# Node attention in a decoder kernel: keys of all groups projected in the routing block, stored to DRAM and loaded back to the nodes' rows

## The chip, the cores and the metric

The kernel runs on one core of one Trainium2 chip. The metric is device time of one execution in microseconds (us). A core has a matrix engine (TensorE, in the profile PE, with PEld for its weight loads), a vector engine (VectorE, DVE), a scalar engine (ScalarE, ACT), GpSimd (POOL) and SyncE (SP), which here only issues transfers (DMAs). Each engine works through its own instructions in order; they meet at semaphores. SBUF is the on-chip memory of 128 partitions, PSUM the one that TensorE writes into, in banks of 512 float32 columns; DRAM is off the core.

## The reference, cut to what matters

A decoder of four layers, each with an attention, a cross attention and a feed-forward part; x has 4 batches of 256 rows and 128 features. The change lies in the first of the twelve parts, an attention in which every row and head chooses two of four nodes. A row has, in each node, its own position among the rows that chose that node, and queries and keys are rotated by that position.

```python
# B, N, D, H, KV, K_NODES, TOP_K = 4, 256, 64, 16, 4, 4, 2 ;  G = H // KV
q = (x @ wq).reshape(B, N, H, D).transpose(0, 2, 1, 3)
k = (x @ wk).reshape(B, N, KV, D).transpose(0, 2, 1, 3)
v = (x @ wv).reshape(B, N, KV, D).transpose(0, 2, 1, 3)
k = jnp.repeat(k, G, axis=1)
logits = (x @ wr).reshape(B, N, H, K_NODES).transpose(0, 2, 1, 3)
tk_vals, tk_idx = jax.lax.top_k(logits, TOP_K)
...
for n in range(K_NODES):
    p = pos[..., n]
    c = cos_c[p]
    s = sin_c[p]
    qr = q * c + _rotate_half(q) * s
    kr = k * c + _rotate_half(k) * s
    scores = jnp.einsum('bhid,bhjd->bhij', qr, kr) * SCALE
    ...
```

Four key groups serve sixteen heads, four heads each. The keys before rotation are the same for all nodes, heads of a group and need only x and wk.

## The kernel before, in words

All twelve parts run on one core, one after another, each as a few blocks; at the end of a block all engines meet. Before the first part, `first_loads` brings the transposed input `XT` and the weights for values and routing; the remaining weights of all early parts are issued by SP at the start of the routing block (`load_rest`): first the columns of wk, then a long list of bulk loads.

The first part (`l0_attn`, L599) has four blocks. `l0_attn_route` (L624) makes the routing logits and values on TensorE, the choice of nodes on VectorE. `l0_attn_turn_routes` (L709) transposes the routes. `l0_attn_heads` (L757) is the attention: 64 steps, s = 4h + b, for head h and batch b. Then the output is projected (L474).

In `l0_attn_heads` the 128 partitions hold 4 nodes of 32 frequencies each, and the two halves of a key or query (64 features) stand side by side as `a` = 0, 1. To have the keys in this layout, the weights `wk` stand in the pack four times over, once per node (`heads_by_half`), and each group's keys are projected in four chunks (two halves of the features by two halves of the 1024 rows) of 128 x 512. `project_k` (L886) is the product, `copy_k` (L983) the copy by ScalarE into `k_both`, a tile in the free tail of `large_weights`, with the factor 1/8. The chunks of group 0 come before the first step. Those of group g + 1 come one each in the last four steps of group g, so in steps 12 to 15, 28 to 31 and 44 to 47. They use the one PSUM bank `projected`, which the queries use too: `free_place` lets each product wait until the one before it in that bank was taken (queries by VectorE, keys by ScalarE).

In each step, the engines do, each in the order of its own loop:

- TensorE: `score(s + 1)` (mask products L914 and L919, then L926), `weigh(s - 2)` (L945, L947), `turn(s - 1)` (L936), the key chunk if there is one (L892), `project_q(s + 3)` (L900).
- ScalarE: exponents (L1017), the first scaling (L1027), `copy_out(s - 2)` (L1040), `copy_turned(s - 1)` (L1034), the key chunk (L988), then at b = 0 the sines of the next head (L1008, L1009), at b = 1 `turns` of the head after the next (L999, from the positions that SP loaded), at b = 3 `fold` (L1004).
- VectorE: the maxima (L1107), the rotation of the query of step s + 2 (L1089 to L1096), shares, then that query times the choices, `q_slots` (L1101), and the sum of both choices (L1120).
- GpSimd: `rotate_k(s)` (L1141 to L1155), up to two steps ahead, since its result has two places; it waits for the key copies of its group, the sines of the head and the scores of step s - 2. At b = 0 and 1 it also reduces the turns of the next head (L1159, L1162).
- SP: per head, in this order, positions (L837, four DMAs), choices (L844, four DMAs), query weights (L830), masks (L851, L853), each behind a wait for the place that it overwrites. At the start it first stores the routes to DRAM (L857 to L859) and waits for that before it loads the choices of head 0.

## Time and profile before

| | us |
|---|---|
| timed runs, median of 3 | 1800.94 (1800.65 to 1803.33) |
| the profiled execution | 1800.34 |
| its span, first to last instruction | 1798.5 |
| busy in the span: PE, PEld, DVE, ACT, POOL | 1347.0, 1029.5, 1041.5, 745.1, 450.6 |

The profile is one execution, taken by the hardware profiler. Busy times say how long an engine worked, not what set the end; the timeline (start, duration, engine, line, operation, tiles written <- read, shapes, count; in brackets the idle time before it and what ended that) and the waits show this. "Granted clock" is the share of TensorE's full 2.4 GHz that it was given. An instruction marked SPq is the issue of a DMA, not its transfer.

### The profile page before, as it was taken

Reading aid. Unit: us, or ns where it says so; the run is one execution under the profiler, and the core shown is the slowest. Engines: PE = TensorE matmul, PEld = TensorE weight load, DVE = VectorE, ACT = ScalarE, POOL = GpSimd, SP = SyncE. Lnnn points to the kernel's source line nnn. Section 1 sums busy time; section 2 is a strip of 40 time slices with the busy share of each in tenths; the row PEclk is TensorE's granted clock in tenths of the full one; section 3 lists DMA queues with packets and bytes.
Section 4 is the critical chain, followed back from the end, with each engine's and each line's share of the span. In section 5 each row is a group of like instructions: output and inputs, shape, how many; then the busy total and the mean of one; then the engine's idle time right before and its main releaser. Section 6 shows DMA issues by size and latency. Waiting matters only on the chain. (4 is left out here: it accounts for less than half of the span.)

```text
span 1798.5 us, 24939 instructions
## 1 busy us (share of the span) xinstructions
PE 1347.0 (75%) x8843; PEld 1029.5 (57%) x8843; DVE 1041.5 (58%) x2283; ACT 745.1 (41%) x1635; POOL 450.6 (25%) x428
## 2 busy tenths in 40 slices
PE   5898888888776897774674984857845967968785
PEld 3676667677644564561452973645633764744663
DVE  4787777777445576214556536444355738636744
ACT  4577767867222564232231222004213325535441
POOL 2787877787111000110100311010001000000000
PEclk7999898999877899796786996869977988989897
DMA  7011111110010100440001520000020002000100
GB/s 237 27 40 44 37 29 44 36 31 17 1 61 1 36 1 1 130 136 0 1 14 59 173 79 1 1 0 1 1 93 0 1 1 45 2 1 6 40 1 12
DMA packets 30554, 64.73 MB, mean 36 GB/s; under 512 B 5536, under 2 KB 16928, under 8 KB 29920
## 3 DMA queue, kind: packets, MB, share of 16 engines
q1 hardware_dynamic: 29408, 60.91, 10.8%
q0 software_dynamic: 1024, 2.23, 0.5%
q8 instruction: 72, 1.18, 0.3%
q14 instruction: 50, 0.41, 0.1%
HBM read 54.94 MB, written 4.13 MB: 33 GB/s over the span
## 5 line engine op out<-in xcount | busy, mean ns | idle before, releaser
L188 POOL TENSOR_TENSOR rstd<-spread,minus_half 128x4 f32<-128x4 f32 x36 | 36.8, 1023 | 969.0 <-DVE spread L170 969.0
L926 PE MATMUL l0h_scores<-l0h_k_rot,l0h_q_slots 128*128 128x128 f32 (+1 forms) x1024 | 205.6, 351 | 0.0
L926 PEld LDWEIGHTS l0h_scores<-l0h_k_rot,l0h_q_slots 128*128 128x128 f32 x1024 | 171.7, 211 | 14.0
L1017 ACT ACTIVATE l0h_scores<-l0h_scores,l0h_top 128x128 f32<-128x128 f32 (+1 forms) x256 | 100.9, 395 | 13.2 <-DVE l0h_top L1107 13.0
L1152 POOL TENSOR_TENSOR l0h_k_part<-large_weights,l0h_sines 128x512 f32<-128x512 f32 x64 | 81.2, 1269 | 71.1 <-PE l0h_scores L926 34.1
L900 PE MATMUL l0h_projected<-XT,l0h_wq 128*128 128x256 f32 x256 | 70.7, 401 | 19.1 <-ACT large_weights L988 16.4
L1153 POOL TENSOR_TENSOR l0h_k_rot<-large_weights,l0h_cosines 128x512 f32<-128x512 f32 x64 | 81.0, 1266 | 0.0
L1101 DVE TENSOR_TENSOR l0h_q_slots<-l0h_q_rot,l0h_chosen 128x1024 f32<-128x1024 f32 x64 | 78.3, 1224 | 0.5 <-issue 0.3
L1477 ACT ACTIVATE l0n_probs<-l0n_scores,l0n_top 128x256 f32<-128x256 f32 x128 | 53.9, 483 | 38.9 <-DVE l0n_top L1508 38.8
L1027 ACT ACTIVATE l0h_probs<-l0h_scores,l0h_share 128x128 f32<-128x128 f32 (+1 forms) x128 | 46.9, 417 | 55.8 <-DVE l0h_share L1114 55.8
L1107 DVE TENSOR_REDUCE l0h_top<-l0h_scores 128x2 f32<-128x256 f32 (+1 forms) x128 | 65.1, 546 | 6.2 <-PE l0h_scores L926 6.1
L900 PEld LDWEIGHTS l0h_projected<-XT,l0h_wq 128*128 128x128 f32 x256 | 45.2, 196 | 35.1 <-ACT large_weights L988 27.1
L1089 DVE TENSOR_TENSOR l0h_q_part<-l0h_projected,l0h_sines 128x512 f32<-128x512 f32 x64 | 43.9, 686 | 35.1 <-PE l0h_projected L900 35.1
L914 PE MATMUL l0h_scores<-l0h_key_masks,l0h_query_picks 4*128 4x128 bf16 (+1 forms) x256 | 26.9, 260 | 38.9 <-DVE l0h_probs L1120 38.9
L1159 POOL TENSOR_SCALAR l0h_sines<-l0h_cosines 128x1024 f32<-128x1024 f32 x14 | 50.8, 3632 | 17.3 <-ACT l0h_cosines L999 17.3
L1017 ACT ACTIVATION_READ_ACCUMULATOR l0h_scores<-l0h_scores,l0h_top 128x1 f32 x256 | 53.1, 207 | 0.0
L1154 POOL TENSOR_TENSOR l0h_k_rot<-l0h_k_rot,l0h_k_part 128x256 f32<-128x256 f32 x64 | 46.5, 726 | 5.0
L1120 DVE SCALAR_TENSOR_TENSOR l0h_probs<-l0h_scores,l0h_share,l0h_probs 128x128 f32<-128x128 f32 (+1 forms) x128 | 47.1, 408 | 0.9 <-ACT l0h_probs L1027 0.9
L2154 POOL DMA_INDIRECT l1e_rows<-l1f_rows,l1e_token_int x16 | 25.6, 1602 | 86.5 <-DVE l1e_token_int L2264 85.9
L1155 POOL TENSOR_TENSOR l0h_k_rot<-l0h_k_rot,l0h_k_part 128x256 f32<-128x256 f32 x64 | 46.5, 727 | 0.0
L1508 DVE TENSOR_REDUCE l0n_top<-l0n_scores 128x4 f32<-128x1024 f32 x32 | 39.1, 1223 | 10.7 <-PE l0n_scores L1429 10.5
L1113 DVE RECIPROCAL l0h_scores<-l0h_total 128x4 f32<-128x4 f32 x64 | 11.5, 180 | 56.9 <-ACT l0h_scores L1017 56.1
(769 smaller groups left out, 3608.7 us busy)
## 6 DMA issues: line engine op xcount, KB each, us to landing
l1e_experts<-in_l_experts SPq DMA_DIRECT2D x16, 768.0 KB, 4.4
l0e_experts<-in_l_experts SPq DMA_DIRECT2D x15, 578.0 KB, 4.5
l0h_chosen<-l0h_chosen_dram SPq DMA_DIRECT2D x64, 128.0 KB, 2.9
small_weights<-in_w_l_ffn SPq DMA_DIRECT2D x1, 4016.0 KB, 13.1
l0h_pos<-l0h_pos_dram SPq DMA_DIRECT2D x56, 64.0 KB, 2.0
large_weights<-in_w_l_xattn SPq DMA_DIRECT2D x1, 2632.0 KB, 9.2
l3f_late<-l3f_values SPq DMA_DIRECT2D x2, 1040.0 KB, 7.0
l0h_wq<-in_l_wq SPq DMA_DIRECT2D x16, 128.0 KB, 2.9
```

Of the source, the lines that this page charges most:

```text
L900: mm = nc.tensor.matmul(out[:, part * S:(part + 1) * S], wq[:, h % 2, part * P:(part + 1) * P], k.XT[:, b * S:(b + 1) * S], start=True, st ...
L926: mm = nc.tensor.matmul(at[:, slot], q_slots[:, s % 2, slot, part, i * P:(i + 1) * P], k_rot[:, s % 2, part, 0:KEYS[i][1]], start=False, s ...
L1017: last = nc.scalar.activation(one, one, ACT.Exp, bias=top[:, s % 2, i, slot:slot + 1], accum_out=total[:, s % 2, i, slot:slot + 1])
L1027: nc.scalar.activation(prob(s, i), unit(scores, s, i)[:, 0], ACT.Copy, scale=share[:, s % 2, i, 0:1]).then_inc(scaled, 1)
L1101: nc.vector.tensor_tensor(q_slots[:, s % 2], bc(q_rot[:].unsqueeze(1), [P, CHOICES, 2, S]), chosen_of(s), ALU.mult).then_inc(slots_ready, 1)
L1107: nc.vector.tensor_reduce(top[:, s % 2, i], unit(scores, s, i), AX.X, ALU.max, negate=True)\
L1120: last = nc.vector.scalar_tensor_tensor(prob(s, i), unit(scores, s, i)[:, 1], share[:, s % 2, i, 1:2], prob(s, i), ALU.mult, ALU.add)
L1152: nc.gpsimd.tensor_tensor(k_part[:], source, at_batch(sines, s), ALU.mult)
L1153: link(g, nc.gpsimd.tensor_tensor(k_rot[:, s % 2], source, at_batch(cosines, s), ALU.mult))
L1154: nc.gpsimd.tensor_tensor(k_rot[:, s % 2, 0], k_rot[:, s % 2, 0], k_part[:, 1], ALU.subtract)
L1159: link(g, nc.gpsimd.tensor_scalar(sines[:, h % 2], cosines[:, h % 2], ROUND, ROUND, ALU.add, ALU.subtract))
L1477: last = nc.scalar.activation(probs[:, u % 2, o, i], scores[:, u % 2, o, i], ACT.Exp, bias=top[:, u % 2, o, i:i + 1])
```

## The change

The keys of all four groups are projected in the routing block, in the layout of the weights as given (a pair of groups fills 128 partitions): four products of 128 x 512 on TensorE behind the values, four copies by ScalarE, with the factor 1/8, into two places of `heads_t` that are written by the attention only later, and two stores by SP to a DRAM tensor `k_dram`. In `l0_attn_heads` the products and copies of keys are gone, and the bank `projected` holds queries alone. SP loads each group's keys into `k_both` in two halves (512 rows each), each with four DMAs, one per node, all reading the same DRAM rows. GpSimd's rotation waits for the half it needs. The pack holds wk once instead of four times. A later part shares two counters with another, to free semaphores.

```diff
-                     ("wk", KV0 * 4 * D0), ("wo", 8 * P)):
+                     ("wk", KV0 * D0), ("wo", 8 * P)):
...
 def l0_attn_route(...)
+        keys_ps = k.ps("l0r_keys_ps", [P, 3, BANK], ctx)
+        key_products, keys_taken = k.counted("products", "ready taken_by_scalar")
+        key_chunks = [(pair, half) for pair in range(KV0 // 2) for half in range(2)]
+        of_half = lambda half: slice(half * BANK, (half + 1) * BANK)
...
+                pe.wait_ge(k.loaded_projections, 16)
+                for n, (pair, half) in enumerate(key_chunks):
+                    if n >= 3:
+                        pe.wait_ge(keys_taken.sem, keys_taken.base + n - 2)
+                    nc.tensor.matmul(keys_ps[:, n % 3, :], W("wk")[:, pair * P:(pair + 1) * P], k.XT[:, of_half(half)],
+                                     start=True, stop=True).then_inc(key_products.sem, 1)
...
                 k.load_rest(sp)
+                for pair in range(KV0 // 2):
+                    sp.wait_ge(keys_taken.sem, keys_taken.base + 2 * (pair + 1))
+                    sp.dma_start(k_dram[2 * pair:2 * pair + 2].rearrange("g d n -> (g d) n"), heads_t[:, 6 + pair])\
+                        .then_inc(k_stored, 16)
...
+                for n, (pair, half) in enumerate(key_chunks):
+                    act.wait_ge(key_products.sem, key_products.base + n + 1)
+                    nc.scalar.activation(heads_t[:, 6 + pair, of_half(half)], keys_ps[:, n % 3, :], ACT.Copy,
+                                         scale=D0 ** -0.5).then_inc(keys_taken.sem, 1)
...
 def l0_attn_heads(...)
+                def load_keys(g, half):
+                    if g >= 1:
+                        sp.wait_ge(k_rotated, G0 * B * g - 2 + 2 * half)
+                    sp.wait_ge(k_stored, 16 * (KV0 // 2))
+                    columns = slice(half * BANK, (half + 1) * BANK)
+                    rows = k_dram[g].rearrange("(a f) n -> f a n", a=2)[:, :, columns]
+                    for n in range(NODES):
+                        sp.dma_start(k_both[n * FREQS:(n + 1) * FREQS, :, columns], rows).then_inc(k_loaded[half], 16)
...
                 load_weights(0)
-                load_weights(1)
+                load_keys(0, 0)
                 sp.wait_ge(routes_stored, 48)
                 load_chosen(0)
                 load_masks(0)
+                load_keys(0, 1)
+                load_weights(1)
                 load_chosen(1)
                 load_masks(1)
                 for h in range(2, H0):
+                    if h % G0 == 1:
+                        load_keys(h // G0, 0)
                     load_positions(h)
                     load_chosen(h)
                     load_weights(h)
+                    if h % G0 == 1:
+                        load_keys(h // G0, 1)
                     load_masks(h)
...
                 def project_q(s):
                     h, b = step(s)
-                    out = free_place(("q", s))
+                    if s >= 1:
+                        pe.wait_ge(q_taken, s)
...
-                pe.wait_ge(k.loaded_projections, 16)
-                for chunk in range(4):
-                    project_k(chunk)
                 for s in range(AHEAD):
                     project_q(s)
                 pe.wait_ge(turns_ready, 2)
-                pe.wait_ge(k_copied, 4)
...
-                    if k_chunk_at(s) is not None:
-                        project_k(4 * (s // (G0 * B) + 1) + k_chunk_at(s))
...
-                copy_k(0)
                 fold(0)
-                copy_k(1)
                 sines_of(0)
-                copy_k(2)
-                copy_k(3)
                 fold(1)
                 sines_of(1)
...
-                    if k_chunk_at(s) is not None:
-                        copy_k(4 * (s // (G0 * B) + 1) + k_chunk_at(s))
...
                 def rotate_k(s):
                     h, b = step(s)
-                    g.wait_ge(k_copied, 4 * (h // G0) + (2 if b < 2 else 4))
+                    g.wait_ge(k_loaded[b // 2], 16 * NODES * (h // G0 + 1))
```

## Rows read from the trace of the kernel before

**Rows 1.** The page's first line: span and instructions.

```profile
span 1798.5 us, 24939 instructions
```

**Rows 2.** Timeline, VectorE: q_slots at the last step of heads 2, 4, ...

```profile
111.19 1.22 DVE L1101 TENSOR_TENSOR l0h_q_slots<-l0h_q_rot,l0h_chosen 128x1024 f32<-128x1024 f32 x1
...
167.22 1.22 DVE L1101 TENSOR_TENSOR l0h_q_slots<-l0h_q_rot,l0h_chosen 128x1024 f32<-128x1024 f32 x1
...
219.43 1.22 DVE L1101 TENSOR_TENSOR l0h_q_slots<-l0h_q_rot,l0h_chosen 128x1024 f32<-128x1024 f32 x1
...
276.11 1.22 DVE L1101 TENSOR_TENSOR l0h_q_slots<-l0h_q_rot,l0h_chosen 128x1024 f32<-128x1024 f32 x1
...
301.56 1.22 DVE L1101 TENSOR_TENSOR l0h_q_slots<-l0h_q_rot,l0h_chosen 128x1024 f32<-128x1024 f32 x1
...
328.45 1.22 DVE L1101 TENSOR_TENSOR l0h_q_slots<-l0h_q_rot,l0h_chosen 128x1024 f32<-128x1024 f32 x1
...
384.94 1.22 DVE L1101 TENSOR_TENSOR l0h_q_slots<-l0h_q_rot,l0h_chosen 128x1024 f32<-128x1024 f32 x1
...
435.83 1.22 DVE L1101 TENSOR_TENSOR l0h_q_slots<-l0h_q_rot,l0h_chosen 128x1024 f32<-128x1024 f32 x1
```

**Rows 3.** Waits, 48 to 365 us: who waited for whom: total, times, longest.

```profile
POOL l0h_k_part L1152 <- ACT large_weights L988: 22.4, 4, 7.2
...
PE l0h_projected L900 <- ACT large_weights L988: 12.6, 10, 2.8
```

**Rows 4.** Timeline of step 29, a step with a key chunk.

```profile
244.15 1.02 PE L892 MATMUL l0h_projected<-XT,large_weights 128*128 128x512 f32 x2
...
247.29 0.60 ACT L988 ACTIVATE large_weights<-l0h_projected 128x512 f32<-128x512 f32 x1
...
247.95 1.62 PE L900 MATMUL l0h_projected<-XT,l0h_wq 128*128 128x256 f32 x4 [2.78 <-ACT large_weights L988]
```

**Rows 5.** Windows: length, busy PE, PEld, DVE, ACT, POOL; PEclk, DMA share, GB/s.

```profile
16.00:20.00 4.00, 0.00 (x0) 0.00 (x0) 3.86 (x8) 1.69 (x4) 0.00 (x0) 0.97 1.03 382
20.00:22.00 2.00, 0.00 (x0) 0.00 (x0) 1.87 (x4) 0.00 (x0) 0.00 (x0) 0.50 1.07 418
...
31.00:32.00 1.00, 1.00 (x2) 0.50 (x2) 0.36 (x1) 1.00 (x2) 0.00 (x0) 0.50 0.97 209
195.00:200.00 5.00, 5.00 (x20) 4.21 (x18) 4.86 (x11) 2.86 (x11) 3.63 (x1) 0.50 0.55 132
201.00:206.00 5.00, 5.00 (x34) 4.16 (x33) 3.71 (x8) 3.20 (x12) 4.88 (x5) 1.00 0.19 62
```

**Rows 6.** DMA issues, 0 to 80 us: count, KB each, median us to landing.

```profile
l0h_chosen<-l0h_chosen_dram SPq DMA_DIRECT2D x12, 128.0 KB, 2.8
...
l_attn_weights<-in_w_l_attn SPq DMA_DIRECT2D x1, 933.0 KB, 14.3
```

**Rows 7.** Timeline: SP's first choices; GpSimd's rotation of step 22.

```profile
33.06 1.74 SPq L844 DMA_DIRECT2D l0h_chosen<-l0h_chosen_dram  x4
...
180.58 1.28 POOL L1152 TENSOR_TENSOR l0h_k_part<-large_weights,l0h_sines 128x512 f32<-128x512 f32 x1
```

**Rows 8.** Timeline of the routing blocks: ScalarE's value copies, VectorE's last operation, first transposes' copy.

```profile
15.63 2.05 ACT L669 COPY l0a_values<-l0r_values_ps 128x512 f32<-128x512 f32 x4 [1.57 <-PE l0r_values_ps L646]
...
22.87 0.28 DVE L704 TENSOR_TENSOR l0a_mix<-l0r_second,l0r_top 128x128 f32<-128x128 f32 x1
...
25.78 1.22 DVE L750 CAST l0a_chosen_t<-l0t_chosen_ps 128x1024 bf16<-128x1024 f32 x1 [2.63 <-PE l0t_chosen_ps L732]
```

**Rows 9.** Timeline ahead of the first step: sines, first query, first slots.

```profile
37.93 1.13 ACT L1009 ACTIVATE l0h_cosines<-l0h_cosines,quarter_turn 128x1024 f32<-128x1024 f32 x1
...
40.09 1.97 PE L900 MATMUL l0h_projected<-XT,l0h_wq 128*128 128x256 f32 x4 [2.39 <-ACT large_weights L988]
...
42.10 0.69 DVE L1089 TENSOR_TENSOR l0h_q_part<-l0h_projected,l0h_sines 128x512 f32<-128x512 f32 x1 [6.64 <-PE l0h_projected L900]
...
44.37 1.23 DVE L1101 TENSOR_TENSOR l0h_q_slots<-l0h_q_rot,l0h_chosen 128x1024 f32<-128x1024 f32 x1
```

More of the change, by code:

```diff
@@ L704, in _ @@
                 nc.vector.tensor_tensor(mixes[:, :, 1], second[:], top[:], ALU.mult)
-        for counted, count in ((logits_ready, 1), (values_ready, 1), (shifted, 1), (exps_ready, 1)):
+        for counted, count in ((logits_ready, 1), (values_ready, 1), (shifted, 1), (exps_ready, 1),
+                               (key_products, len(key_chunks)), (keys_taken, len(key_chunks))):
             counted.base += count
@@ L754, in l0_attn_turn_routes, with l0_attn_heads @@
             counted.base += count
-def l0_attn_heads(k, W, values, mix, absent_t, chosen_t, pos_t, heads_t):
+def l0_attn_heads(k, W, values, mix, absent_t, chosen_t, pos_t, heads_t, k_dram, k_stored):
     nc = k.nc
@@ L763, in l0_attn_heads @@
     AHEAD = 3
-    K_CHUNKS = [(0, 0), (1, 0), (0, 1), (1, 1)]
     KEYS = [(0, P), (BANK, S)]
     step = lambda s: divmod(s, B)
-    k_chunk_at = lambda s: s % (G0 * B) - (G0 - 1) * B if s < STEPS - G0 * B and s % (G0 * B) >= (G0 - 1) * B else None
-    ring = [("k", c) for c in range(4)] + [("q", s) for s in range(AHEAD)]
-    for s in range(STEPS):
-        if k_chunk_at(s) is not None:
-            ring.append(("k", 4 * (s // (G0 * B) + 1) + k_chunk_at(s)))
-        if s + AHEAD < STEPS:
-            ring.append(("q", s + AHEAD))
-    place = {item: n for n, item in enumerate(ring)}
     with ExitStack() as ctx:
@@ L816, in l0_attn_heads @@
             .rearrange("p (o w) -> p o w", o=CHOICES)
-        k_place = lambda chunk: {1: out_ps[:].rearrange("p a s -> p (a s)"), 2: turned[:]}.get(chunk, projected[:])
         inverse = lambda s: scores[:, s % 2, CHOICES * P:CHOICES * P + TB * CHOICES].rearrange("p (i o) -> p i o", i=TB)
@@ L877, in _ @@
                 pair_of = lambda t, g: values[:, t, g // 2 * 2:g // 2 * 2 + 2].rearrange("p g d -> p (g d)")
-                def free_place(item):
-                    n = place[item]
-                    if n >= 1:
-                        kind, index = ring[n - 1]
-                        pe.wait_ge(q_taken if kind == "q" else k_copied, index + 1)
-                    return projected[:]
-                def project_k(chunk):
-                    g, (part, half) = chunk // 4, K_CHUNKS[chunk % 4]
-                    if chunk == 3:
-                        pe.wait_ge(k_copied, 1)
-                    out = free_place(("k", chunk)) if chunk >= 4 else k_place(chunk)
-                    w = W("wk")[:, (2 * g + part) * P:(2 * g + part + 1) * P]
-                    nc.tensor.matmul(out, w, k.XT[:, half * BANK:(half + 1) * BANK], start=True, stop=True)\
-                        .then_inc(projected_ready, 1)
                 def project_q(s):
                     h, b = step(s)
-                    out = free_place(("q", s))
+                    if s >= 1:
+                        pe.wait_ge(q_taken, s)
                     pe.wait_ge(wq_loaded[h % 2], 16 * (h // 2 + 1))
                     for part in range(2):
-                        mm = nc.tensor.matmul(out[:, part * S:(part + 1) * S],
+                        mm = nc.tensor.matmul(projected[:, part * S:(part + 1) * S],
                                               wq[:, h % 2, part * P:(part + 1) * P],
@@ L982, in _ @@
             def _(act):
-                def copy_k(chunk):
-                    g, (part, half) = chunk // 4, K_CHUNKS[chunk % 4]
-                    act.wait_ge(projected_ready, place["k", chunk] + 1)
-                    if g >= 1:
-                        act.wait_ge(k_rotated, G0 * B * g - 2 + 2 * half)
-                    nc.scalar.activation(k_both[:, part, half * BANK:(half + 1) * BANK],
-                                         k_place(chunk), ACT.Copy, scale=D0 ** -0.5)\
-                        .then_inc(k_copied, 1)
                 def turns(h):
@@ L1085, in rotate_q @@
                 def rotate_q(s):
-                    v.wait_ge(projected_ready, place["q", s] + 1)
+                    v.wait_ge(projected_ready, s + 1)
                     v.wait_ge(trig_ready, step(s)[0] + 1)
@@ L2671, in _ @@
                     k.gchain(g, nc.gpsimd.memset(half[:], 0.5))
[L2672 removed]
+                    g.wait_ge(summed, before + 1)
                     nc.gpsimd.tensor_tensor(norms[:], norms[:], half[:], ALU.pow).then_inc(rooted, 1)
```

30 lines of the change are left out of this document (17 added, 13 removed).

## The prediction

> **What bounds the kernel now.** The page comes first: the span is 1798.5 us [rows 1]; the timed runs have a median of 1800.94 us and the profiled execution took 1800.34 us, so 1.84 us lie around its span and it stands 0.6 us under the median. I count gains in that execution and take them off the median. The change touches only the first sublayer, so the view that matters is the timeline of its head loop, and in it one instruction that occurs once per step: VectorE's write of q_slots, L1101 (64 steps, four per head). Its starts at the last step of heads 2, 4, 6, ..., 14 cut the loop into pairs of heads [rows 2]. The pairs (3,4), (7,8), (11,12) contain a change of key group: 167.22 - 111.19 = 56.03, 276.11 - 219.43 = 56.68 and 384.94 - 328.45 = 56.49 us, together 169.20. The pairs (5,6), (9,10), (13,14) have none: 219.43 - 167.22 = 52.21, 328.45 - 276.11 = 52.34 and 435.83 - 384.94 = 50.89, mean 51.81. The reader should see that no engine explains this by its share of busy time; the excess sits where keys are projected.
>
> The waits view says what the excess is [rows 3]: TensorE's query projection L900 waits 12.6 us in all for ScalarE's key copy L988, in ten cases, and GpSimd's key rotation L1152 waits 22.4 us in four cases for the same copy, up to 7.2 us at once. The timeline of one such step shows it [rows 4]: the key chunk is projected at 244.15 (1.02 us) into the PSUM bank that queries use too; ScalarE, in order, copies it only at 247.29 because exponents and two copies of the step come first; the next query projection starts at 247.95, after 2.78 us of idling. VectorE then turns that query late, and the step is longer.
>
> **The group changes: what is removed.** Twelve chunks (4 to 15) leave the loop: 12 matmuls of 1.02 us on TensorE and 12 copies of 0.60 us on ScalarE [rows 4], with the 12.6 us of TensorE's waits. They overlap other work in part, so I don't add them; the pairs measure what they cost together. If the pairs with a group change come down to the mean of the others, the gain is 169.20 - 3 x 51.81 = 13.8 us, which is near the 12.6 us of waiting, got by another way. Bounds: at the fastest pair, 169.20 - 3 x 50.89 = 16.5; at two heads like the slowest ordinary one (328.45 - 301.56 = 26.89, twice 53.78) it is 169.20 - 3 x 53.78 = 7.9 [rows 2]. I take 13.8, because three ordinary pairs give it.
>
> Why an ordinary head differs: after the sines of the next head are made on ScalarE, TensorE has idled, and in 195 to 200 us its granted clock is 0.50 (1.2 GHz), against 1.00 (2.4 GHz) in 201 to 206 us [rows 5]. Some heads fall into that longer than others. The Trainium skill says the same of loops with pauses (TensorE: Matmul & The Clock Gate, "HAM oscillation — how this bites in real kernels"): a pause throttles TensorE again and each new burst starts cold. That speaks against this change, since it takes matmuls out of the loop; by that rule the saving would be the 7.9, not the 13.8, and it is a rival below.
>
> **The group changes: what is added.** For each group two loads of four DMAs (128 KB each, 64 runs of 2 KB), issued by SP. First half of group g: SP waits until step 16g-3 is rotated. Behind that wait stand the positions, choices, weights and masks of head 4g+1; the earliest needed are the positions, by ScalarE at the second step of head 4g-1. POOL rotates up to two steps ahead, a head takes 25.5 to 26.9 us by [rows 2] and so a step about 6.5; eight issues at 1.74 us per four plus 2.8 us to landing [rows 6, 7] make 6.3 us, inside two steps. If the cover is gone, ScalarE waits for the difference. The half itself has the same 13 us until step 16g is to be rotated, and needs 1.74 + 2.8 = 4.5. Second half: it stands behind the wait for the choices of head 4g+1, which ends when q_slots of the last step of head 4g-1 is written. At an ordinary place that write starts at 167.22 and lasts 1.22 us [rows 2], and the rotation that would need the half starts at 180.58 [rows 7]. Nine issues (choices, weights, keys) at 0.435 us and 2.8 us to landing end at 168.4 + 3.9 + 2.8 = 175.1: slack 5.5 us. So both are costed at nothing; the cover is POOL's distance. SP is moved past nothing else there, and the masks behind the second half wait for a later event anyway.
>
> **The routing: what is added.** Four 512-column products on TensorE after the values, four copies on ScalarE after its value copies, two 512 KB stores on SP. ScalarE is free at 15.63 + 2.05 = 17.7, VectorE holds the block until 22.87 + 0.28 = 23.15 [rows 8]. A product costs 1.02 us at the full clock [rows 4] and twice that at the half; the copies 0.60. The granted clock is 0.97 over 16 to 20 us (so 2.4 GHz nearly throughout) and 0.50 at 20 to 22 [rows 5], so the fast price is the nearer: products end by about 15.6 + 4 x 0.9 = 19.2, copies by 20, the second store is issued by about 21. Cost nothing; with the slow price copies end at about 23.2 and the store's issue holds the block's end by 0.7. TensorE being busy later could keep the clock, now 0.50 before the block's end [rows 5], up for the transposes behind it: at most half of the 2.6 us from that end to VectorE's first copy of them, L750 at 25.78 [rows 8], so 1.3 us of gain. I take 0 between -0.7 and +1.3.
>
> **The first steps.** Removed: four products and four copies ahead of the first step. The first query projection (L900, 40.09) waits for the last key copy, and VectorE's first rotation starts at 42.10 [rows 9]. Afterwards the query is projected as soon as its weights are in, and the next late thing is the sines: ScalarE has them at 37.93 + 1.13 = 39.06 [rows 9], with one key copy of 0.60 us [rows 4] between its fold and them in its own order (L1045 to L1048), so 38.5. The first rotation moves from 42.10 to 38.5, 3.6 us, and the rest of the chain follows it; GpSimd's first key rotation waits for the same sines and moves too, if keys are there.
>
> They are late if the queue is. The last bulk load, 933 KB, takes 14.3 us to land [rows 6]: transfers wait behind each other, and the two key stores queue behind it. The bulk runs at 418 GB/s in 20 to 22 us, the 2 KB route stores at 209 GB/s in 31 to 32 [rows 5]. The 1.05 MB of keys cost 2.5 to 5.0 us at these rates; 0.39 MB less of wk gives back 0.9. So the route stores, after which SP now goes on at 33.06 [rows 7], end at 34.6 to 37.1. The choices of head 0 then take 1.74 to issue and 2.8 to land, and the 0.52 MB of keys ahead of them another 1.3 to 2.5: 40.4 to 44.1. VectorE wants them where it writes the first q_slots, now 44.37 - 42.10 = 2.3 us behind the first rotation [rows 9], so at 40.8. The first query's weights, 128 KB queued ahead of both, are in by 35 to 37.5, within the same loss. It is 0 to 3.3 us; the stored runs of 4 KB are nearer to the bulk, and I take 0.3: gain 3.3, from 0.3 to 3.6. The Trainium skill (DMA: Bandwidth & Descriptors, "Anatomy of one DMA — SWDGE (gpsimd) path") prices one DMA at 2.0 us plus bytes at 436 GB/s, most of the fixed part being the receipt from the target memory; by it, an estimate, a 512 KB store lands in 3.2 us and no loss would remain. The trace's 14.3 us is longer, and the trace decides.
>
> The pack without copies of wk, the shared counters of the later sublayer and the staging of keys in heads_t (its places 6 and 7 are written only from head 12 on) issue nothing new: 0.
>
> **Sum.** 13.8 + 3.3 = 17.1 us off 1800.94: 1783.8.
>
> **Rivals.** (a) Clock: every head after the change behaves like the slowest ordinary one. Gain 7.9 + 3.3 = 11.2, 1789.7. For it: boundary heads lose matmuls. Against it: the ordinary pair (9,10) is one head of 301.56 - 276.11 = 25.45 us and one of 26.89 [rows 2]. (b) Queue: the key stores and loads eat the start but 0.3 us. Gain 14.1, 1786.8. For it the 14.3 us of [rows 6], against it the bulk rate. (c) The change doesn't free the boundary: POOL's wait for the copy becomes a wait for the load, the late sums stay, and only the start is won: 1800.94 - 3.3 = 1797.6. Against it: 13 us of time for a 4.5 us load, and the 12.6 us are TensorE's, not POOL's. (d) Slower: key loads land as late as the bulk load, 14.3 us instead of 2.8. The second halves pass their slack by 11.5 - 5.5 = 6.0 us, three times, 18.0; at the start the first half, issued by about 35, would land at 49, some 10 us behind the sines, which takes the 3.6 us and about 7 more. The balance is 13.8 - 18.0 - 7, a loss of 11.2: 1812.1. It decides from about 4.6 us past the slack, where a boundary has lost what it won. For it: nothing but that row; the loop's DMA traffic is light (0.19 in 201 to 206 us [rows 5]).
>
> **Numbers.** Chances: forecast 0.62, (a) 0.17, (b) 0.12, (c) 0.06, (d) 0.03. Faster than 0.2% (3.6 us, about what a measurement of this kernel can tell from no change): forecast, (a) and (b), 0.91; within: (c), 0.06; slower: (d), 0.03. The forecast's best is 16.5 + 3.6 + 1.3 = 21.4, so 1779.5, and I set the low end at 1779. The high end covers (a) and (b), and (a) with 1.5 us less at the start: 1791.
>
> **What would show it.** The pairs (3,4), (7,8), (11,12) near 52 us by L1101; no wait of L900 for a copy; L1152 of steps 16, 32 and 48 released by scores, not by a DMA; the first L1089 near 38.5 us; the route stores landed by about 35 us. The forecast is wrong if those pairs stay over 54, if the granted clock falls in most heads after the sines, if L1152 is released by key loads, or if the first L1089 or L1101 waits for a DMA.

## The result and the profile after

The changed kernel takes 1776.39 us (median of four, 1775.83 to 1779.20) where the kernel before takes 1801.31 us beside it: a ratio of 0.9859, interval 0.9847 to 0.9871, a gain of 24.9 us. The forecast was 17.1 us, 1783.8, with a range that ended at 1779. The sign was right, and so were the two places named, the group changes and the first steps; but the gain is 7.8 us larger, more than the range allowed, because the term for the group changes took the ordinary pairs of heads for a base that does not move.

The first line of the page after, to [rows 1]:

```profile
span 1774.0 us, 24906 instructions
```

The head loop in windows from one q_slots of a pair's last step to the next (L1092, which was L1101), the pairs (3,4) to (13,14) one after the other, first of the kernel after. Columns: window, length, busy PE, PEld, DVE, ACT, POOL with counts, granted clock PEclk, DMA share, GB/s.

```profile
110.34:162.19 51.85, 45.32 (x264) 37.26 (x264) 40.26 (x89) 38.68 (x108) 43.02 (x37) 0.90 0.19 58
162.19:212.14 49.95, 42.85 (x264) 35.20 (x264) 40.11 (x90) 39.26 (x108) 43.05 (x37) 0.97 0.14 40
212.14:264.48 52.34, 45.74 (x264) 37.54 (x264) 40.26 (x90) 39.06 (x108) 43.02 (x37) 0.90 0.21 58
264.48:314.14 49.66, 42.81 (x264) 35.19 (x264) 40.10 (x89) 38.70 (x108) 43.01 (x37) 0.97 0.14 40
314.14:363.66 49.52, 42.72 (x264) 35.26 (x264) 40.03 (x90) 38.88 (x108) 43.08 (x37) 0.97 0.23 61
363.66:414.61 50.95, 44.35 (x264) 36.40 (x264) 40.16 (x89) 39.05 (x108) 42.96 (x37) 0.93 0.13 34
```

The same six windows of the kernel before, cut at the starts of [rows 2]:

```profile
111.19:167.22 56.03, 48.18 (x272) 37.19 (x272) 40.41 (x89) 41.10 (x112) 42.97 (x37) 0.94 0.12 35
167.22:219.43 52.21, 45.59 (x264) 37.44 (x264) 40.32 (x90) 39.11 (x108) 43.02 (x37) 0.90 0.15 38
219.43:276.11 56.68, 48.53 (x272) 37.36 (x272) 40.33 (x90) 41.36 (x112) 43.03 (x37) 0.94 0.13 35
276.11:328.45 52.34, 45.80 (x264) 37.53 (x264) 40.32 (x90) 38.74 (x108) 43.03 (x37) 0.90 0.13 38
328.45:384.94 56.49, 48.63 (x272) 37.58 (x272) 40.41 (x90) 40.99 (x112) 43.03 (x37) 0.94 0.12 35
384.94:435.83 50.89, 44.28 (x264) 36.41 (x264) 40.15 (x90) 39.11 (x108) 43.06 (x37) 0.93 0.11 34
```

The reader should see two things. The pairs with a group change fall from 169.20 to 153.71 us, 15.49 less. But the ordinary pairs, whose code the change doesn't touch, fall too, from 155.44 to 150.56, 4.88 less; and in the kernel after each pair's length goes with its granted clock (0.97 at 49.5 to 50.0, 0.93 at 50.9, 0.90 at 51.9 to 52.3 us). In the kernel before, the pairs with a change had the higher clock of the two kinds.

GpSimd's key rotation (L1143, was L1152) no longer waits for a copy. Waits of 48 to 435 us, to [rows 3]:

```profile
POOL l0h_k_part L1143 <- PE l0h_scores L938: 30.7, 29, 4.5
```

Neither the query projection (L912, was L900) nor GpSimd has a row for key copies or key loads in that stretch. The loads land 3.0 us after issue, the two stores of 512 KB 10.9 (DMA issues; the loads' row stands beside [rows 6]):

```profile
large_weights<-l0a_k_dram SPq DMA_DIRECT2D x32, 128.0 KB, 3.0
```

The first steps, in the timeline, to [rows 7] and [rows 9]:

```profile
34.12 1.83 SPq L865 DMA_DIRECT2D l0h_chosen<-l0h_chosen_dram  x4
...
37.65 1.13 ACT L1006 ACTIVATE l0h_cosines<-l0h_cosines,quarter_turn 128x1024 f32<-128x1024 f32 x1
...
38.89 0.69 DVE L1080 TENSOR_TENSOR l0h_q_part<-l0h_projected,l0h_sines 128x512 f32<-128x512 f32 x1 [2.74 <-ACT l0h_cosines L1006]
...
41.17 1.23 DVE L1092 TENSOR_TENSOR l0h_q_slots<-l0h_q_rot,l0h_chosen 128x1024 f32<-128x1024 f32 x1
```

VectorE's first rotation moved from 42.10 to 38.89 us and waits for the sines; SP's first choices moved from 33.06 to 34.12.

Between these two profiles the span shrank by 24.5 us: 3.20 up to the first q_slots, 1.25 lost in steps 1 to 3, 1.10 lost in heads 1 and 2, 15.49 and 4.88 in the pairs, nothing in head 15, and 3.29 behind the loop (1342.39 us from the last q_slots to the end before, 1339.10 after).

### The profile page after: what moved, and what is told of

It is laid out like the page before. It is cut to its first block and busy times, and to the rows that moved or that the text cites. A ratio compares the mean times of both kernels' runs of the same rounds, so it can differ in the third digit from the quotient of the medians.

```text
span 1774.0 us, 24906 instructions
## 1 busy us (share of the span) xinstructions
PE 1327.7 (75%) x8819; PEld 1023.1 (58%) x8819; DVE 1040.9 (59%) x2283; ACT 737.6 (42%) x1623; POOL 450.5 (25%) x428
## 5 line engine op out<-in xcount | busy, mean ns | idle before, releaser
L938 PEld LDWEIGHTS l0h_scores<-l0h_k_rot,l0h_q_slots 128*128 128x128 f32 x1024 | 169.5, 208 | 13.8
L1014 ACT ACTIVATE l0h_scores<-l0h_scores,l0h_top 128x128 f32<-128x128 f32 (+1 forms) x256 | 100.7, 394 | 13.6 <-DVE l0h_top L1098 13.4
L1143 POOL TENSOR_TENSOR l0h_k_part<-large_weights,l0h_sines 128x512 f32<-128x512 f32 x64 | 81.1, 1268 | 43.5 <-PE l0h_scores L938 30.7
L1092 DVE TENSOR_TENSOR l0h_q_slots<-l0h_q_rot,l0h_chosen 128x1024 f32<-128x1024 f32 x64 | 78.4, 1225 | 0.5 <-issue 0.3
L912 PE MATMUL l0h_projected<-XT,l0h_wq 128*128 128x256 f32 x256 | 69.0, 394 | 7.6 <-DVE l0h_q_rot L1083 4.8
L926 PE MATMUL l0h_scores<-l0h_key_masks,l0h_query_picks 4*128 4x128 bf16 (+1 forms) x256 | 26.5, 257 | 50.9 <-DVE l0h_probs L1111 50.9
L912 PEld LDWEIGHTS l0h_projected<-XT,l0h_wq 128*128 128x128 f32 x256 | 45.2, 197 | 13.6 <-DVE l0h_q_rot L1083 6.2
L926 PEld LDWEIGHTS l0h_scores<-l0h_key_masks,l0h_query_picks 4*128 4x128 bf16 x256 | 7.3, 93 | 73.8 <-DVE l0h_probs L1111 62.8
L1104 DVE RECIPROCAL l0h_scores<-l0h_total 128x4 f32<-128x4 f32 x64 | 11.5, 180 | 58.2 <-ACT l0h_scores L1014 57.3
```

What stands on the lines that cost most here:

```text
L912: mm = nc.tensor.matmul(projected[:, part * S:(part + 1) * S], wq[:, h % 2, part * P:(part + 1) * P], k.XT[:, b * S:(b + 1) * S], start=Tr ...
L938: mm = nc.tensor.matmul(at[:, slot], q_slots[:, s % 2, slot, part, i * P:(i + 1) * P], k_rot[:, s % 2, part, 0:KEYS[i][1]], start=False, s ...
L1014: last = nc.scalar.activation(one, one, ACT.Exp, bias=top[:, s % 2, i, slot:slot + 1], accum_out=total[:, s % 2, i, slot:slot + 1])
L1092: nc.vector.tensor_tensor(q_slots[:, s % 2], bc(q_rot[:].unsqueeze(1), [P, CHOICES, 2, S]), chosen_of(s), ALU.mult).then_inc(slots_ready, 1)
L1143: nc.gpsimd.tensor_tensor(k_part[:], source, at_batch(sines, s), ALU.mult)
```

## The experiments

**Is the gain of the ordinary pairs luck?** The first theory was that the removed work is worth the predicted 17 us, and the rest is chance: low stretches of the clock fall elsewhere when a loop is shifted. The second was that without the key work the ordinary heads and the later parts are faster too. Two and four VectorE fills behind the routes shift the whole loop with no other change, in either kernel.

```diff
                 nc.vector.tensor_copy(absent_t[:], absent_ps[:])
+                for _ in range(2):
+                    k.vchain(v, nc.vector.memset(idle[:], 0.0))
```

> The kernel before with two VectorE fills of 512 columns (about 0.5 us each, an estimate) chained behind the last copy of the block that turns the routes, so that the whole head loop and all behind it start about 1 us later and do the same work. Theory 1 (of the 24.5 us by which the span became shorter about 17 are the removed work, the rest is the granted clock, whose low stretches fall elsewhere once the loop is shifted): the time is not simply 1 us more; it moves by up to several us either way (1797 to 1806), the pairs of ordinary heads take anything from 49.5 to 52.5 us, and a pair's time follows its granted clock (0.90 at 52, 0.97 at 49.7). Theory 2 (removing key work speeds the ordinary heads and the later sublayers too): 1802 us within 1.5, and the three ordinary pairs keep 52.2, 52.3 and 50.9 us within 0.5.

> The same with four fills, about 2 us later. Theory 1: between 1796 and 1807 us, and not in line with the run with two fills. Theory 2: 1803 us within 1.5, ordinary pairs as in the kernel before.

> The kernel after with the two fills. Theory 1: between 1773 and 1784 us, the mean of several such shifts nearer to 1780 than to 1776.4, and ordinary pairs between 49.5 and 52.5 us by their granted clock. Theory 2: 1777.4 us within 1.5, ordinary pairs of 49.7 to 51 us as in the kernel after.

> The kernel after with four fills. Theory 1: between 1773 and 1785 us, not in line with the run with two. Theory 2: 1778.4 us within 1.5.

Measured: ratios to the kernel before of 1.0019 (1.0004 to 1.0033), 1.0024 (1.0012 to 1.0037), 0.9879 (0.9863 to 0.9896) and 0.9880 (0.9863 to 0.9896). The first q_slots start at 46.49 and 47.45 (before: 44.37) and at 41.93 and 43.52 us (after: 41.17). Yet all six pairs keep their lengths within 0.15 us, and with them their clocks. Two windows of before_late2, pairs (5,6) and (9,10), against 52.21 and 52.34 us:

```profile
171.84:224.12 52.28, 45.68 (x264) 37.51 (x264) 40.24 (x90) 39.06 (x108) 43.03 (x37) 0.90 0.14 38
...
280.83:333.19 52.36, 45.83 (x264) 37.51 (x264) 40.24 (x89) 38.68 (x108) 43.00 (x37) 0.90 0.14 38
```

after_late2 has 49.97 and 49.69 us there, as the kernel after. So the first theory falls for the pairs: their pattern comes with the kernel, not with the moment. Outside them it does vary, in kernels of both kinds: heads 1 and 2 together take either 50.2 or some 51.2 us, steps 1 to 3 from 16.6 to 18.0. The medians (1807.61, 1807.02, 1780.28 and 1780.01 us) are 0.1 to 4.1 us above the ranges of the second theory, and the first two are at or past the end of those of the first as well. The times were a miss for both; the pairs decide between them.

**Is it the clock?** A pause of the kernel after, at the start of head 6. ScalarE makes the next sines and loads a table until 184.56 us, so exponents, VectorE's sums and with them TensorE's next products come late (TensorE's timeline; the first line is a step without a pause, for comparison; then a window behind the pause, columns as above):

```profile
146.85 1.89 PE L938 MATMUL l0h_scores<-l0h_k_rot,l0h_q_slots 128*128 128x256 f32 x8
...
184.20 1.03 PE L912 MATMUL l0h_projected<-XT,l0h_wq 128*128 128x256 f32 x4
188.56 0.39 PE L926 MATMUL l0h_scores<-l0h_key_masks,l0h_query_picks 4*128 4x128 bf16 x4 [3.33 <-DVE l0h_probs L1111]
...
190.18 3.40 PE L938 MATMUL l0h_scores<-l0h_k_rot,l0h_q_slots 128*128 128x256 f32 x8
```

```profile
189.70:193.20 3.50, 3.50 (x13) 2.81 (x12) 3.36 (x9) 2.06 (x9) 3.43 (x1) 0.51 0.49 155
```

TensorE stands still for 3.33 us, the granted clock then falls from 1.00 to 0.50 (1.2 GHz), and the second half of the scores takes 3.40 us where it takes 1.89 at a granted clock of 1.00 (at 146.85). Whether a pause is followed by such a stretch differs from head to head, and its length does not tell: pauses of 3.30 us end at 164.12 and at 316.08 us, and the clock over the next 4 us is 1.00 behind the first and 0.57 behind the second. The second set of runs fills the pause with products that nobody reads:

```diff
                     if s >= 2:
                         weigh(s - 2)
+                    if s % B == 1 and 1 <= s // B < H0 - 1:
+                        pe.wait_ge(turned_copied, s - 1)
+                        for _ in range(14):
+                            nc.tensor.matmul(turned[:, 0:3 * P], k.ident16[:], bc(k.ones16[:].unsqueeze(1), [P, 3, P]),
+                                             start=True, stop=True, skip_group_check=True)
                     if s >= 1:
                         turn(s - 1)
```

> The kernel before, with 14 products of 384 bf16 columns that nobody reads, put by TensorE between the weighing and the turning of the step in whose end it pauses for the next head's sines (heads 1 to 14): about 0.16 us each at the full clock (an estimate from the 0.28 us of the 256-column pair of masks), 2.2 us in a pause of some 3.3. Theory 3 (a head takes about 24.2 us, plus about 1.2 us for each stretch at a granted clock of 0.50 that follows its pause; the pairs with a group change had 6 such stretches in the kernel before and the three ordinary pairs 8, so the change is worth 16.8 us in the loop by itself and the other 3.6 us of the loop's gain are 3 stretches fewer): the stretches at 0.50 go, ordinary pairs fall to about 48.5 us, pairs with a change to 53.5 to 54.3, the time by 14 x 1.2 = 17 us to about 1785. Rival (ordinary heads are slower in the kernel before for another reason, such as a later key rotation): ordinary pairs stay 1 to 2 us longer than in the kernel after with the same products.

> The kernel after with the same 14 products. Theory 3: no stretch at 0.50 in heads 3 to 14, every head 24.2 to 24.5 us, every pair about 48.4, the time 11 x 1.2 = 13 us less, about 1763; against the kernel before with the same products 16.8 + 3.2 = 20 us less. If the products delay the turning instead, heads are 25 us or more and the time doesn't fall.

> The kernel after with 7 products in each pause instead of 14, some 1.1 us of the 3.3. Theory 3: the stretches at 0.50 become fewer or go; heads are 24.2 to 24.5 us where there is none and about 1.2 us longer where there is one, so the time lies between 1763 and 1776.4 in steps of 1.2. If the products help in another way than by the clock, a head's time no longer goes with its stretches at 0.50.

Measured: before_fill 1784.60 us (ratio 0.9888, 0.9870 to 0.9907), after_fill 1762.97 us (0.9770, 0.9751 to 0.9788), after_fill7 1764.95 us (0.9796, 0.9779 to 0.9813). The six pairs of before_fill, then those of after_fill:

```profile
111.73:165.55 53.82, 50.02 (x302) 37.98 (x301) 40.19 (x90) 41.16 (x112) 42.97 (x37) 1.00 0.13 37
165.55:214.41 48.86, 45.80 (x294) 36.85 (x293) 39.94 (x89) 39.45 (x108) 43.08 (x37) 1.00 0.14 41
214.41:268.42 54.01, 50.02 (x302) 37.99 (x301) 40.18 (x90) 41.62 (x112) 42.99 (x37) 1.00 0.13 37
268.42:316.72 48.30, 45.77 (x294) 36.85 (x293) 39.95 (x89) 38.89 (x108) 43.11 (x37) 1.00 0.18 41
316.72:370.54 53.82, 50.02 (x302) 37.99 (x301) 40.20 (x89) 41.16 (x112) 42.97 (x37) 1.00 0.13 37
370.54:419.39 48.85, 45.78 (x294) 36.85 (x293) 39.87 (x89) 39.45 (x108) 43.06 (x37) 1.00 0.12 35
sum 307.66, PE 287.40 PEld 224.51 DVE 240.33 ACT 241.74 POOL 258.19; mean PE 47.90 PEld 37.42 DVE 40.05 ACT 40.29 POOL 43.03
```

```profile
107.89:156.24 48.35, 45.75 (x294) 36.82 (x293) 39.87 (x90) 38.94 (x108) 43.10 (x37) 1.00 0.23 63
156.24:205.15 48.91, 45.78 (x294) 36.83 (x293) 39.94 (x90) 39.53 (x108) 43.06 (x37) 1.00 0.13 41
205.15:254.05 48.90, 45.74 (x293) 36.82 (x293) 39.88 (x90) 39.52 (x108) 43.08 (x37) 1.00 0.23 62
254.05:302.39 48.34, 45.74 (x293) 36.81 (x293) 39.95 (x89) 38.94 (x108) 43.07 (x37) 1.00 0.15 41
302.39:350.74 48.35, 45.75 (x294) 36.83 (x293) 39.88 (x90) 38.95 (x108) 43.08 (x37) 1.00 0.22 63
350.74:399.64 48.90, 45.74 (x294) 36.81 (x293) 39.87 (x89) 39.51 (x108) 43.05 (x37) 1.00 0.13 35
sum 291.75, PE 274.50 PEld 220.93 DVE 239.39 ACT 235.39 POOL 258.44; mean PE 45.75 PEld 36.82 DVE 39.90 ACT 39.23 POOL 43.07
```

This settles it. With the clock at 1.00 throughout these pairs, the ordinary ones of the two kernels are alike (146.01 and 146.15 us in sum), and the six pairs differ by 307.66 - 291.75 = 15.91 us: the key work alone. Low clock cost the pairs 324.64 - 307.66 = 16.98 us before and 304.27 - 291.75 = 12.52 after; the difference, 4.46 us, is the rest of the 20.37 that the six pairs gained. All of it is in the ordinary pairs, where low clock cost 9.43 us before and 4.41 after; in the pairs with a change it cost 7.55 before and 8.11 after. The rows agree with that: the clock stands at 1.00 or at 0.50, so twice the missing clock times the length gives 48.3 us at 0.50 in the six windows before and 36.9 after, so 0.35 and 0.34 us lost for each. With half the products, heads 5, 6, 8 and 14 keep a low stretch and take 25.4 to 25.5 us; the other heads from 3 to 13 have none and take 24.2 to 24.5. after_fill is the fastest version, 13.4 and 11.8 us under the two medians of the kernel after (1776.39 and, later, 1774.77).

**The two halves of the change alone.** start_only keeps the projections at the group changes; loop_only keeps only those of group 0 ahead of the first step.

```diff
 start_only, against the kernel after (the wait alone; products and copies stand as in the kernel before)
...
-                    g.wait_ge(k_loaded[b // 2], 16 * NODES * (h // G0 + 1))
+                    if h < G0:
+                        g.wait_ge(k_loaded[b // 2], 16 * NODES)
+                    else:
+                        g.wait_ge(k_copied, done + 4 * (h // G0 - 1) + (2 if b < 2 else 4))
 loop_only, against the kernel after (the wait alone)
...
-                    g.wait_ge(k_loaded[b // 2], 16 * NODES * (h // G0 + 1))
+                    if h < G0:
+                        g.wait_ge(k_copied, done + (2 if b < 2 else 4))
+                    else:
+                        g.wait_ge(k_loaded[b // 2], 16 * NODES * (h // G0))
```

> The kernel after, but only group 0's keys come from DRAM; those of groups 1 to 3 are projected and copied at the group changes as in the kernel before. Theory 3: first rotation of VectorE at 38.9 us as after, pairs of heads 3 to 14 as before (56.0, 52.2, 56.7, 52.3, 56.5, 50.9 us, boundary sum 169), the time 3 us under the kernel before, 1 to 5 with the first steps' clock. If the stored keys do more for the loop than the group changes, ordinary pairs are near 50 us and the time falls by 7.

> The kernel after, but group 0's keys are projected and copied at the head of the loop as before, and groups 1 to 3 come from DRAM. Theory 3: first rotation near 42 us, pairs of heads 3 to 14 as after (boundary sum 153.7, ordinary sum 150.6), the time about 20 us under the kernel before (18 to 23). The two halves together, 3 and 20, make the whole difference of the kernel after.

Measured: ratios 0.9972 (0.9961 to 0.9984) and 0.9872 (0.9849 to 0.9894); the medians, 1797.31 and 1782.43 us, are 5.4 and 20.3 under the kernel before beside them, 25.7 together. start_only has the six pairs of the kernel before (324.80 us in sum, against 324.64), loop_only those of the kernel after (304.49, against 304.27). Pair (5,6) of each:

```profile
163.70:215.94 52.24, 45.64 (x264) 37.47 (x264) 40.31 (x89) 39.11 (x108) 43.06 (x37) 0.90 0.14 38
```

```profile
165.98:215.96 49.98, 42.84 (x264) 35.20 (x264) 40.09 (x90) 39.31 (x108) 43.07 (x37) 0.97 0.14 40
```

So the clock's 4.46 us come with the projections leaving the loop, and with nothing at the start. Why their leaving takes the low stretch from heads 5, 6, 9 and 10 is not shown. Over the profiles whose loop isn't shifted, the first q_slots start at 43.33 to 44.64 us where group 0 is projected in the head block (five, mean 44.3) and at 39.12 to 41.17 where it is loaded (eight, mean 40.2): 4.1 us, of which the first two profiles showed 3.2.

**What makes the 15.91 us?** Four kernels with the pause filled. The first two are the kernel before with the key copy right behind the exponents, and with a group's first two chunks a step earlier, so that GpSimd need not wait for them. The other two are the kernel after, with the twelve products alone and with products and copies, unread and with no wait on them.

```diff
 fill_copy_early
                     exponents(s)
+                    if k_chunk_at(s) is not None:
+                        copy_k(4 * (s // (G0 * B) + 1) + k_chunk_at(s))
                     scale_first(s)
...
                         copy_turned(s - 1)
-                    if k_chunk_at(s) is not None:
-                        copy_k(4 * (s // (G0 * B) + 1) + k_chunk_at(s))
 fill_early_chunks
-    k_chunk_at = lambda s: s % (G0 * B) - (G0 - 1) * B if s < STEPS - G0 * B and s % (G0 * B) >= (G0 - 1) * B else None
+    k_chunk_at = lambda s: {11: 0, 12: 1, 14: 2, 15: 3}.get(s % (G0 * B)) if s < STEPS - G0 * B else None
 fill_products, ahead of the turning; at: the steps that had a chunk
+                    if at(s):
+                        pe.wait_ge(turned_copied, s - 1)
+                        nc.tensor.matmul(turned[:], W("wk")[:, 0:P], k.XT[:, 0:BANK], start=True, stop=True)
 fill_both, besides, on ScalarE behind copy_turned
+                    if at(s):
+                        nc.scalar.activation(spare[:], k.XT[:, 0:BANK], ACT.Copy, scale=D0 ** -0.5)
```

> The kernel before with the 14 products in the pause, and with ScalarE's copy of a key chunk moved from the end of its step to right behind the exponents. With the pause filled the three pairs with a group change take 161.65 us and the ordinary ones 146.01, so the key work costs 15.6 us there. If it is the copy's late place in ScalarE's order (as the prediction said: the bank that queries use too is held until the copy), the three pairs fall to about 150 us or less and the time by some 10 us to about 1774. If it is the work itself (twelve products of 1.02 us on TensorE, twelve copies of 0.60 on ScalarE, both on the loop's path), or GpSimd's rotation waiting for a copy that can't come earlier, the three pairs stay above 157 us and the time near 1784.

> The kernel before with the 14 products in the pause and with the first two key chunks of a group one step earlier (steps 11, 12, 14, 15 of 16 instead of 12 to 15), so that GpSimd's rotation of the next group's first step finds its half. If GpSimd's wait of 6.2 us per change is what costs, the three pairs fall from 161.65 to 150 or less; if it is the bank and VectorE's late query, they stay within 3 us of 161.65 and GpSimd's wait is gone for nothing.

> The kernel after with the 14 products in the pause and, in the last head of groups 0 to 2, one more product of 512 float32 columns per step that nobody reads (1.02 us, where the kernel before projects its key chunks, ahead of the turning). If the boundary is TensorE's own work, the pairs (3,4), (7,8), (11,12) grow from 145.6 in sum by about 12 us, to 157; if it is the bank that is held until the copy, or GpSimd's wait, by less than 4.

> The same with one copy of 512 columns on ScalarE per step in the place where the kernel before copies its key chunk (12 copies of 0.60 us), from data that is there, so nothing waits for anything new. If products and copies cost by themselves, 145.6 grows by 12 to 16 us; if the bank's wait makes the 16, by less than 7.

Measured: the pairs with a change sum to 162.59 us with the early copy and 162.09 with the early chunks, against 161.65. GpSimd's wait for copies fell from 18.8 to 6.2 us in the second and bought nothing. The early copy only waits for its product (8.5 us in 110 to 165 us), so the bank is held as long as before: TensorE's waits for it are 8.3 us in all, against 8.4. First pair with a change, fill_products and then fill_both, against 48.35 us in after_fill:

```profile
107.83:158.01 50.18, 49.02 (x302) 38.20 (x301) 40.08 (x89) 38.82 (x108) 43.01 (x37) 1.00 0.23 61
```

```profile
107.07:157.77 50.70, 49.02 (x302) 38.15 (x301) 40.07 (x89) 40.94 (x112) 43.02 (x37) 1.00 0.21 60
```

The six pairs go from 291.75 to 296.59 with the products and to 298.25 with the copies: 4.84 and 1.66 us. The products alone gave neither of the two values expected, 12 or under 4, but stand near the second; both together gave 6.50, under the 7. The remaining 9.41 us up to before_fill's 307.66 are put down to the chain from product over copy to the next query, one bank for both. The waits of before_fill over 48 to 435 us have it:

```profile
DVE l0h_q_part L1094 <- PE l0h_projected L900: 14.8, 12, 1.8
...
PE l0h_projected L900 <- ACT large_weights L993: 8.4, 12, 0.9
```

VectorE's wait for the query is 2.4 us in three cases in fill_both, and no row in after_fill. A step of before_fill shows the chain (TensorE's and VectorE's timelines):

```profile
144.18 1.02 PE L892 MATMUL l0h_projected<-XT,large_weights 128*128 128x512 f32 x2
145.89 1.13 PE L900 MATMUL l0h_projected<-XT,l0h_wq 128*128 128x256 f32 x4 [0.69 <-ACT large_weights L993]
...
147.06 0.69 DVE L1094 TENSOR_TENSOR l0h_q_part<-l0h_projected,l0h_sines 128x512 f32<-128x512 f32 x1 [1.76 <-PE l0h_projected L900]
...
149.34 0.16 DVE L1119 TENSOR_TENSOR l0h_share<-l0h_scores,l0a_mix 128x4 f32<-128x4 f32 x1
```

VectorE waits 1.76 us for the query, and the shares of the step stand behind that in its order. Still, the 9.41 us are found by elimination: no run gave the keys a bank of their own.

**How much cover do the loads have?**

```diff
 fill_late_loads, against after_fill (SP's order for head 4g+1)
-                    load_keys(h // G0, 0)
                     load_positions(h)
                     load_chosen(h)
                     load_weights(h)
-                    load_keys(h // G0, 1)
+                    load_keys(h // G0, 0)
                     load_masks(h)
+                    load_keys(h // G0, 1)
```

> The kernel after with the 14 products in the pause, and with a group's first key half loaded behind the weights of head 4g+1 (some 17 us later than before, at about 135.6 instead of 118.5 for group 1) and its second half behind the masks (some 1.3 us later). The prediction costs the loads at nothing, with GpSimd's distance as the cover: then the pairs stay at 145.6 and 146.2 us in sum and the time at 1763 within 1. If the loads had little slack, the pairs with a group change grow by what the rotation waits for, up to several us each.

A miss: 1794.72 us, and the three pairs with a change sum to 174.90 instead of 145.60, 9.8 us more each. First after_fill, the issue of group 1's first half and the rotation of step 16 that reads it; then the same two in fill_late_loads:

```profile
118.49 1.71 SPq L851 DMA_DIRECT2D large_weights<-l0a_k_dram  x4
...
129.25 1.26 POOL L1148 TENSOR_TENSOR l0h_k_part<-large_weights,l0h_sines 128x512 f32<-128x512 f32 x1 [0.30 <-PE l0h_scores L938]
```

```profile
136.37 1.78 SPq L851 DMA_DIRECT2D large_weights<-l0a_k_dram  x4
...
141.24 1.26 POOL L1148 TENSOR_TENSOR l0h_k_part<-large_weights,l0h_sines 128x512 f32<-128x512 f32 x1 [11.52 <-DMA large_weights<-l0a_k_dram]
```

From issue to use are 10.8 us, of which issue and landing take 1.7 + 3.0; the slack is 6.0 us. The second half has less: issued at 135.60, with 1.8 + 3.0 us to landing, used by step 18 at 144.64, it has 4.3. The edit moved the first half by 17.9 and so past its cover. The expectation forgot the limit that the prediction had worked out (13 us from issue to use). What the run says of a first half issued that late is 9.8 us per group change, a wait of 11.5 to 11.9 us of GpSimd in each; the granted clock falls in these heads too (heads 4, 8 and 12: 0.85, 0.95 and 0.85), but the one at 0.95 is as long as the others (34.0, against 33.9 and 34.3 us).

**The kernel after once more.**

> The kernel after, unchanged, once more. Theory 3 with its remainder (the stages behind the head loop run the same work and scatter by some us from one execution to the next, whatever the kernel): the pairs of heads 3 to 14 come out as before within 0.2 us (153.7 and 150.6 in sum), and from the end of the loop to the end of the span it is 1339 to 1346 us, most likely 1342.4 and not the 1339.1 of the first profile; time 1775.8 to 1781. If the change makes the later stages faster, that part is 1339.1 again.

Measured: 1774.77 us, ratio 0.9843 (0.9822 to 0.9865), 1 us below the range expected. The last q_slots of the first profile, then its own:

```profile
434.90 1.23 DVE L1092 TENSOR_TENSOR l0h_q_slots<-l0h_q_rot,l0h_chosen 128x1024 f32<-128x1024 f32 x1
```

```profile
434.05 1.23 DVE L1092 TENSOR_TENSOR l0h_q_slots<-l0h_q_rot,l0h_chosen 128x1024 f32<-128x1024 f32 x1
```

Its span is 1775.1, so 1341.05 us lie behind the last q_slots, against 1339.10 in the first profile, 1342.52 and 1342.47 in after_late2 and after_late4, and 1342.39, 1345.82 and 1342.39 in the kernel before and its two shifted forms. The 3.29 us that the first two profiles differ behind the loop are within what executions scatter there. The pairs up to (11,12) came out as before within 0.21 us; (13,14) did not and took 49.94 instead of 50.95, and head 15, with a low stretch of its own, 22.80 instead of 20.29. At the loop's end the pattern isn't fixed.

## Why the prediction was wrong, step by step

- **The step that failed** is the sum of the group changes: "If the pairs with a group change come down to the mean of the others, the gain is 169.20 - 3 x 51.81 = 13.8 us". The term was sized against ordinary pairs that it took to stand still, and gave them no gain of their own. The runs showed 20.37 us in the six pairs: 15.49 in those with a change and 4.88 in the ordinary ones. The ordinary pairs had carried more low clock than the pairs they were compared with (28.0 us at 0.50 against 20.3, by the windows), and fell to 13.1 when the projections left the loop. The key work by itself is worth 15.91 us at an undisturbed clock, inside the bounds of 7.9 to 16.5; the clock adds 4.46.
- **A coincidence** had made the 13.8 look confirmed: TensorE's waits of 12.6 us, "got by another way". At an undisturbed clock the same waits are 8.4 us and the key work costs 15.9, so the two do not measure the same thing.
- **Part of it could have been read ahead.** The pairs with a change had 7.7 us less at 0.50; at the 0.35 us that the runs show for each, the difference of 13.8 becomes 16.5. The windows of the kernel before had the 7.7, and only the price was missing. With the start that is 19.8 us, 1781.1, still 4.7 above the measured time: the other 4.46 us could be had only as a range, that the clock may give as well as take.
- **Rival (a), the clock,** named the right cause, with the wrong sign in the sum. Behind the pause of 3.33 us the clock falls to 0.50 and the scores take 3.40 us instead of 1.89. By the Trainium skill (TensorE: Matmul & The Clock Gate, "HAM oscillation — how this bites in real kernels") a pause throttles TensorE and the next burst starts cold; the rows at 184.20 to 190.18 us agree. The section counts half of the throttled time as lost: an estimate of 24 us for the 48.3 here, where the filled pause gave back 17.0, and the measurement decides. That taking products out of the loop would bring more of it was the prediction's own inference: in the pairs with a change the time at 0.50 did grow, from 20.3 to 23.8 us, but in the ordinary ones it fell from 28.0 to 13.1. The sign given for being wrong, a lower clock in most heads after the sines, could not tell the cases apart: 11 of the heads 3 to 14 have a mean clock under 1.00 in the kernel before, 9 in the kernel after.
- **The cause at the boundary** was named rightly: products and copies by themselves make 6.50 of 15.91 us, and the bank held by the key chunk, the late query and VectorE's order the other 9.41, by elimination. GpSimd's long wait held nothing that the early chunks could win back. Copying earlier in ScalarE's order won nothing either, since the copy then waited for its product.
- **The first steps,** 3.3 us with the first rotation at 38.5: 38.89 and 3.2 us in the profile, 4.1 us over the later ones. Right, a little short. The feared loss by the queue (rival b) didn't come: SP's choices moved by 1.06 us and VectorE waited for sines. The key stores, issued by SP, took 10.9 us to land; SP waited 0.6 us for them, which cost nothing while VectorE waited for the sines. The estimate of 3.2 us by the Trainium skill (DMA: Bandwidth & Descriptors, "Anatomy of one DMA — SWDGE (gpsimd) path") does not fit these stores, and the measurement decides.
- **The routing at nothing:** right. Products, copies and the second store's issue ended at 20.8, 21.4 and 21.8 us, 0.8 to 1.6 later than forecast, and the last operation of VectorE still ended the block, at 23.23 instead of 23.15.
- **Key loads at nothing:** right. The cover of the first half is 6.0 us where the prediction's numbers gave 13 - 4.5 = 8.5, that of the second 4.3 where they gave 5.5. Rival (d) is refuted: the loads land after 3.0 us; fill_late_loads shows a price of the same kind, but for loads that are issued late.
- **The rest of the kernel at nothing:** right within the scatter behind the loop (1339.1 to 1345.8 us over all profiles). Rival (c) is refuted by the pairs.

The reckoning: 20.4 us in the pairs and 3.2 to 4.1 at the start make 23.6 to 24.5 of the 24.9 us between the medians.

## What to carry to other kernels

A difference between two stretches of one trace prices their work only at the same clock: put the granted clock beside each, correct for it, and ask whether the base itself will move. Where TensorE pauses once per round, whether the clock falls may change with any edit of the round; give that both signs in the range, or fill the pause, which makes two kernels comparable and here was worth 12 to 18 us by itself. A load that costs nothing has a finite cover: read it as use minus issue minus landing before moving it.

## What was not expected of the hardware

The pattern of low stretches over heads 3 to 12 was the same in all profiles of a kind with the pause as it was, also with the loop shifted by 0.8 to 3.1 us, while stages behind the loop scattered by up to 7 us in sum. What picks the heads is open; pauses of one length are followed by a stretch in one head and not in another. And unread products of 384 columns, 14 in a pause of 3.33 us, cost nothing that shows: every head from 2 to 14 of after_fill takes 24.2 to 24.5 us, the length that heads without a low stretch have in the kernel after (24.15 to 24.43).
